# Two state-space scans: one more tile per group keeps its decay sums and exponentials for the end of the step

## The diff under test

Which tiles of a group take their decay sums (TensorE) and exponentials (ScalarE) at the early place of a step, and which at the late place, is decided by `it.b`. Before, tiles 0 and 2 took the early place and tiles 1 and 3 the late one. After, only tile 2 takes the early place. No instruction of the source is added or removed. Both scans run this code. In the step in which tile 0 has lag 9, the stages with lag 6 have tile 3 of the next group (its chunk 3 is projected early, and its chunk 2 goes through `activate_first` at the end of the step); in the step after it, `activate_second` (lag 7) takes chunk 3.

```diff
         EARLY, LATE = ((CC,), (), (), (3,)), ((), (0,), (1,), (2,))
+
+        SUMS_EARLY = 2
...
                 def decays_early(it):
-                    if it.b % 2 == 0:
+                    if it.b == SUMS_EARLY:
                         decays(it)
 
                 def decays_late(it):
-                    if it.b % 2:
+                    if it.b != SUMS_EARLY:
                         decays(it)
...
                 def sums_early(it):
-                    if it.b % 2 == 0:
+                    if it.b == SUMS_EARLY:
                         sums(it)
 
                 def sums_late(it):
-                    if it.b % 2:
+                    if it.b != SUMS_EARLY:
                         sums(it)
```

## What the kernel has to compute

```python
xBC = silu(dconv(xBC, conv_w, conv_b))        # 4 taps
dA = exp(dt * A)

def step(S, inp):
    dA_t, dt_t, x_t, B_t, C_t = inp
    S = S * dA_t[:, :, None, None] + (dt_t[:, :, None] * x_t)[..., None] * B_t[:, None, None, :]
    y = einsum('bhpn,bn->bhp', S, C_t)
    return (S, y)

_, ys = scan(step, S0, xs)
y = ys + Dp * xh
y = y * silu(z)
y = y * rsqrt(mean(y * y, -1) + EPS) * norm_w
return y @ out_w.T
```

## Baseline

| | |
|---|---|
| median of three runs | 4019.13 us |
| profiled execution | 4015.93 us, its span 4013.8 us |
| TensorE busy | 3613.7 us (90%) |
| VectorE busy | 2399.1 us (60%) |
| ScalarE busy | 1765.8 us (44%) |
| GpSimd busy | 1962.4 us (49%) |
| backward scan, 3300 to 3700 us | TensorE 94%, VectorE 77%, ScalarE 57%, GpSimd 51%, granted clock 1.00 |
| table loads of ScalarE ahead of the exponentials, 3250 to 4000 us | 32, of 1283 ns each |

### Profiler output for the unedited kernel

How to read it: one execution, slowest core, us unless ns; L and a number is a source line. 1 busy time by engine, 2 the same in 40 slices (tenths; PEclk the granted TensorE clock), 3 DMA queues, 4 the chain that set the end, 5 groups by cost and what they waited for, 6 DMA issues and landing times. The chain is left out here.

```text
span 4013.8 us, 66738 instructions
## 1 busy us (share of the span) xinstructions
PE 3613.7 (90%) x20878; PEld 3002.5 (75%) x20880; DVE 2399.1 (60%) x4707; ACT 1765.8 (44%) x3085; POOL 1962.4 (49%) x1599
## 2 busy tenths in 40 slices
PE   8699969999999999999463999999979889999998
PEld 8466658888888888888352777777769757777776
DVE  6388833333333333333687777777755567777776
ACT  1478723333333333333013566656633465555553
POOL 2488714333343333422672454555558745455453
PEclk9799979999999999999555999999999989999999
DMA  9133321111111111100682111111137612111211
GB/s 302 44 96 109 98 82 54 50 43 60 39 56 46 47 52 41 62 31 21 212 267 79 50 55 56 56 55 54 45 109 213 191 42 56 56 52 54 59 50 36
DMA packets 201058, 319.30 MB, mean 80 GB/s; under 512 B 21808, under 2 KB 143408, under 8 KB 200704
## 3 DMA queue, kind: packets, MB, share of 16 engines
q1 hardware_dynamic: 180800, 262.95, 20.8%
q0 software_dynamic: 18432, 50.36, 4.1%
q10 hardware_dynamic: 1600, 3.15, 0.2%
HBM read 179.59 MB, written 136.77 MB: 79 GB/s over the span
## 5 line engine op out<-in xcount | busy, mean ns | idle before, releaser
L1107 POOL TENSOR_TENSOR m_ht_lo<-m_act,m_ht_hi 128x492 fp32r<-128x492 f32 x320 | 400.5, 1252 | 859.0 <-DVE m_ht_hi L1057 859.0
L1143 ACT ACTIVATE m_gate<-m_pG,m_gate_bias 128x492 f32<-128x492 f32 x320 | 215.4, 673 | 905.6 <-PE m_pG L1192 886.1
L1063 DVE SCALAR_TENSOR_TENSOR m_prod<-m_pH,m_cols,m_gate 128x492 f32<-128x492 f32 x320 | 233.6, 730 | 575.5 <-ACT m_gate L1143 450.1
L1209 PE MATMUL m_pO<-m_w_hi,m_ht_hi 128*123 128x256 f32 x1280 | 362.0, 283 | 1.7 <-issue 1.5
L1209 PE MATMUL m_pO<-m_w_hi,m_ht_lo 128*123 128x256 f32 x1280 | 359.3, 281 | 0.0
L1209 PE MATMUL m_pO<-m_w_lo,m_ht_hi 128*123 128x256 f32 x1280 | 358.7, 280 | 0.0
L1814 POOL TENSOR_TENSOR mb_seg_hi<-mb_da_hi,mb_upto 128x1024 fp32r<-128x1024 f32 x64 | 121.0, 1890 | 362.9 <-DVE mb_yz L1940 354.3
L1814 POOL TENSOR_TENSOR mf_seg_hi<-mf_da_hi,mf_upto 128x1024 fp32r<-128x1024 f32 x64 | 121.0, 1890 | 347.4 <-DVE mf_yz L1940 338.9
L1192 PE MATMUL m_pH<-m_xt_hi,m_w_hi 128*128 128x492 f32 x640 | 246.2, 385 | 10.7 <-issue 10.7
L1192 PE MATMUL m_pH<-m_xt_lo,m_w_hi 128*128 128x492 f32 x640 | 247.7, 387 | 0.0
L1192 PE MATMUL m_pG<-m_xt_lo,m_w_hi 128*128 128x492 f32 x640 | 247.3, 386 | 0.0
(11 more groups left out here) (456 smaller groups left out, 10825.9 us busy)
## 6 DMA issues: line engine op xcount, KB each, us to landing
m_raw<-in_w_experts SPq DMA_DIRECT2D x32, 768.0 KB, 5.2
dram_buf<-zeros SPq DMA_DIRECT2D x41, 480.0 KB, 7.7
m_x_in<-dram_buf SPq DMA_DIRECT2D x40, 492.0 KB
dram_out<-m_out SPq DMA_DIRECT2D x40, 492.0 KB
dram_xt<-c_xt SPq DMA_DIRECT2D x32, 512.0 KB, 4.8
mf_xt<-dram_xt SPq DMA_DIRECT2D x64, 256.0 KB, 2.7
mb_xt<-dram_xt SPq DMA_DIRECT2D x64, 256.0 KB, 2.7
dram_buf<-zeros SPq DMA_DIRECT2D x32, 320.0 KB, 3.7
```

Of the source, the lines that this page charges most:

```text
L1063: v.scalar_tensor_tensor(out=prod[hc % 2][:], in0=pH[hc % 2][:], scalar=cols[:, 0, bass.ds(e, 1), hc:hc + 1].rearrange("p o c -> p (o c)") ...
L1107: p.tensor_tensor(ht[1][:, hc, :], act_f[hc % 2][:], ht[0][:, hc, :].bitcast(F32), ALU.subtract).then_inc(h_low.sem, 1)
L1143: a.activation(gate[hc % 2][:], pG[hc % 2][:], ACT.Identity, bias=gate_bias[u][:, hc:hc + 1]).then_inc(gated.sem, 1)
L1209: last = t_.matmul(pO[half][0:GP, t, :], ht[a][:, hc, sub * GP:(sub + 1) * GP], pj(b, u, hc), start=(t == 0 and hc == 0 and n == 0), stop= ...
```

## A guess before measuring

The prediction took TensorE as busy 94% of the scans, otherwise waiting for short chains through ScalarE and VectorE. It added 32 x 2.05 = 66 us to 4019 us, giving 4085 us, range 4048 to 4105.

## On the chip

Slower: a run takes 2.1% more time than it did.

The changed kernel took 4101.8 us (median of 4 runs, 4097.87 to 4103.9) beside 4019.39 us for the kernel before: a ratio of 1.0213 with a 95% interval of 1.0197 to 1.0229, or 82 us more. That is 82.4 / 32 = 2.6 us for each of the 2 x 16 groups of tiles. The forecast of 4085 us was on the right side and the time lies within its range, close to the upper end; 66 us of growth were forecast, 82 us were measured.

A forecast was written before the change was run, and what follows sets the result against it.

The forecast's parts named there:

- two more loads per group land between the two silus and delay TensorE: ScalarE, chunk 2's silu to chunk 3's: two loads of 1.28 us each group; chunk 3's silu, awaited by `turn_tokens`, ends 2.05 us later.
- late sums fill TensorE's wait for the gate: Step after tile 0's sums: about 1 us of matmuls fills `turn_y`'s 0.74 us wait; VectorE can run 0.46 us ahead.
- nothing behind the shift takes it up: Behind chunk 3's silu: scan, z projection and VectorE's chain follow `turn_tokens`, with no slack seen for the 2.05 us.
- the sum: Both scans, 16 groups each: 32 x 2.05 = 66 us more, added to 4019 us, giving 4085 us.
- this wait would stay: TensorE, third tile's sums: their wait for the second tile's exponentials stays, since both sides shift; no size given.
- The rival, that the loads run in idle time: ScalarE: loads don't delay chunk 3's silu, leaving only the filled wait, 32 x 0.74 = 24 us less; faster at 0.06.

## Looking back

### Why the prediction had the direction and the main cost, and left out a term

The main cause of the 82 us is two table loads of ScalarE, 1.28 us each, which the moved exponentials of the first tile bring in between the silu of chunk 2 and that of chunk 3. TensorE cannot turn the first tile's tokens before the latter. With those exponentials replaced by copies of the same length, which need no load, the kernel took 3990.3 us; with them moved behind the silu, loads and all, 3993.05 us; where they stand in the change, 4101.8 us (4019.39 us before it). The second cause, about 31 of the 82 us, is TensorE's clock, which fell to half behind that wait in most groups.

- **That two more loads per group land between the two silus and delay TensorE: right.** The chain from the start of the first silu to the end of the second was forecast at 5.4 us and measured at 3539.78 - 3534.39 = 5.39 us. Turning the tokens started 5.44 us behind the first silu instead of 3.04 us, 2.4 us later in every group. The Trainium skill, "ScalarE: Activation LUTs", section "What ACT_TABLE_LOAD costs", gives about 1283 ns for a load, which the trace shows, and a drain of about 1380 ns with it, 2.66 us for each switch. This trace has no such drain: the silu ends at 3534.99, the load starts at 3535.00 and the exponentials at 3536.30.
- **That late sums fill TensorE's wait for the gate: right, and worth more than was put into the sum.** The wait fell from 11.8 to 0.9 us per scan. The sum counted 0.46 us per group for it, the time by which VectorE could run ahead. The kernel with the sums late and the exponentials out of the way gained 23 us, 0.7 us per group.
- **That nothing behind the shift takes it up: right for the shift.** With TensorE kept busy during its wait by unused matmuls, the kernel was 1.37% slower than before, 55 us or 1.7 us per group, which is 2.4 - 0.7. The forecast had 2.05 us per group; by this term alone it would have been 11 us too high.
- **What failed: the sum took the matmuls behind the wait at their old speed.** It priced the wait as a mere shift. In fact a wait of 2.2 us was followed by a stretch at half the clock in 21 of the 28 groups that are neither first nor last in a scan. In one of them the stretch lasted about 6.8 us, and TensorE's work from the scan to the next decay sums took 7.57 instead of 4.39 us. Keeping TensorE busy in that wait brought the clock in the scans back to 1.00 and took 31 us off (17 to 44 by the intervals), 0.95 us per group on average. That term was missing. The two misses, 31 us left out and 11 us too much, are 20 us, where the measured change is 16 us above the forecast one; that they offset each other in part is luck. The Trainium skill, "TensorE: Matmul & The Clock Gate", section "What's actually happening", has 1.2 GHz as the idle level of the engine's clock; the trace agrees, with 0.50 granted behind the wait.
- **Why a stretch 3.2 us longer costs only about 1 us:** the average is over groups with and without a fall of the clock, and TensorE was not alone in setting the pace. In the backward scan of the changed kernel a group with a fall of 6.8 us took 50.49 us and one without took 49.39, 1.1 us less; in the forward scan the difference was 1.5 us. Counted by the number of falls, that is about 25 us for the 28 middle groups, an estimate beside the 31 us measured. The group without a fall waited 1.22 us for the second tile's exponentials; the one with it, coming late, did not. That covers part of the difference between 3.2 and 1.1 us; the rest is not shown. This is also where the sentence failed that this wait would stay: it went from 16.2 to 3.4 us in the backward scan, and with TensorE kept busy and its clock at 1.00 it was 16.0 us.
- **The rival, that the loads run in idle time, at 3995 us:** it did not hold where the change put the exponentials, but it describes the kernel with them one place further on, at 3993.05 us.

The split of the loss is thus: 2.4 us per group of wait less 0.7 us of gain, 55 us in all, and about 31 us for the clock. The two add up to 86 us, as the ratio of 1.0213 does on 4019 us; the medians differ by 82 us, which lies within the interval of that ratio (79 to 92 us). What decides whether the clock falls behind one of these waits stays open: the groups in which it did not fall had the same wait of 2.25 us.

### What to carry to other kernels

Before moving an activation, write down the order of functions on ScalarE across the seam of two steps and count where the tables change; then ask of each load whether it stands ahead of something another engine waits for. Here the same two further loads cost 109 us (3993 against 4102) in one place and nothing in the next. And when a change gives TensorE a new wait of a few microseconds, look at the granted clock behind it: the matmuls that follow may cost more as well.

### What the runs showed of the hardware

- Idle times of 2.18 to 2.25 us, between stretches in which TensorE was busy almost throughout, were followed by a stretch at half the clock in 21 of 28 groups, of about 6.8 us in 15 of them, and by none in seven. In the group at 3539.83 us it began some 1.6 us after TensorE had taken up work again. In the kernel before, between 3400 and 3900 us, the longest wait was 1.22 us and the clock stayed at 1.00; but near the end of its backward scan a wait of 1.57 us, up to 3958.73 us, with one of 0.89 us shortly before it, was followed by the half clock as well (the scan there took 3.11 us instead of 2.00).
- Matmuls whose results nobody reads made a kernel faster: ten of them per group, 2.5 us of work put into the idle time, took the time from 1.0213 to 1.0137 of the kernel before.
- A table load ran back to back with the activations on either side of it, 1.28 us and no more. In the kernel with the exponentials moved on, two more loads per group fell into ScalarE's idle time; the gate behind them (load at 3518.43, gate at 3519.72) started 0.36 us later behind the silu than before the change, and TensorE did not wait for it.
